# A graph layer's node chunks: rows 13 to 15 of the first three chunks move from VectorE to ScalarE

**Trace summary.** How to read it: one execution, slowest core, us unless ns; L and a number is a source line. 1 busy time by engine, 2 the same in 40 slices (tenths; PEclk the granted TensorE clock), 3 DMA queues, 4 the chain that set the end, 5 groups by cost and what they waited for, 6 DMA issues and landing times.

```text
span 682.2 us, 15181 instructions
## 1 busy us (share of the span) xinstructions
PE 531.5 (78%) x3726; PEld 509.5 (75%) x3726; DVE 562.8 (83%) x2565; ACT 507.3 (74%) x1281; POOL 523.5 (77%) x404
## 2 busy tenths in 40 slices
PE   0348898989889998889889769788988979985500
PEld 0347798979789898779879659788977969975500
DVE  7899999999999999999989779888788798863400
ACT  2268898989989899899888668878768778954200
POOL 5743488888888888888888888888888888888883
PEclk9999979898979799998797798868769795977855
DMA  8677879798979897989797797798778868564331
GB/s 206 144 184 198 229 169 235 178 248 174 243 178 231 186 234 175 248 179 251 178 220 170 151 238 171 154 209 196 158 169 212 185 151 197 110 135 52 38 23 11
DMA packets 259848, 119.68 MB, mean 175 GB/s; under 512 B 236596, under 2 KB 250292, under 8 KB 259764
## 3 DMA queue, kind: packets, MB, share of 16 engines
q1 hardware_dynamic: 211380, 84.44, 48.6%
q0 software_dynamic: 34576, 18.40, 20.9%
q10 hardware_dynamic: 13808, 15.87, 7.7%
HBM read 71.75 MB, written 48.07 MB: 176 GB/s over the span
## 4 chain that ended last, share of the span: by engine, by line
POOL 48%; DVE 17%; issue 13%; PE 10%; ACT 4%; DMA 4%; POOLq 1%; ACTq 0%; DVEq 0%; SPq 0%
POOL out L439 31%; POOL dst_t L413 9%; POOL edge_x L413 8%; DVE stats L738 5%; PE pick_ps L1005 4%; DVE node_out L809 3%; ACT node_out L509 2%; PE sums_ps L1017 1%; PE sums_ps L1018 1%; DVE stats L858 1%; DVE node_out L829 1%; DMA out<-node_out 1%; PE z_ps L1060 1%; DVE final L752 1%; DMA node_x<-in_x 1%
## 5 line engine op out<-in xcount | busy, mean ns | idle before, releaser
L439 POOL DMA_INDIRECT out<-final,scatter_idx x196 | 316.0, 1612 | 59.8 <-issue 59.1
L509 ACT ACTIVATE node_out<-node_x,shift,rstd 128x96 f32<-128x96 f32 x637 | 261.2, 456 | 29.1 <-issue 29.0
L1005 PE MATMUL pick_ps<-onehot,node_out 128*96 x1568 | 182.0, 280 | 91.9 <-ACT node_out L509 90.3
L1005 PEld LDWEIGHTS pick_ps<-onehot,node_out 128*96 128x96 f32 x1568 | 175.9, 195 | 102.2 <-issue 101.9
L738 DVE BATCH_NORM_STATS2 stats<-node_x 128x6 f32<-128x96 f32 x784 | 159.6, 246 | 0.2 <-DMA node_x<-in_x 0.2
L809 DVE TENSOR_TENSOR node_out<-node_out,node_x 128x192 f32<-128x192 f32 x392 | 132.8, 341 | 26.1 <-DMA edge_x<-in_x,src_idx 14.1
L413 POOL DMA_INDIRECT dst_t<-in_x,src_idx x100 | 104.9, 1049 | 54.8 <-issue 28.7
L413 POOL DMA_INDIRECT edge_x<-in_x,src_idx x96 | 100.2, 1044 | 29.3 <-issue 28.4
L1060 PE MATMUL z_ps<-w_src,src_t 97*128 97x192 f32 x392 | 107.4, 357 | 5.0 <-issue 4.1
L1061 PE MATMUL z_ps<-w_dst,dst_t 96*128 96x192 f32 x392 | 100.3, 338 | 0.0
L1062 PE MATMUL z_ps<-w_attr,attr_t 128*128 128x192 f32 x392 | 99.6, 336 | 0.0
(11 more groups left out here) (98 smaller groups left out, 655.3 us busy)
## 6 DMA issues: line engine op xcount, KB each, us to landing
node_x<-in_x SPq DMA_DIRECT2D x48, 768.0 KB
out<-node_out SPq DMA_DIRECT2D x48, 768.0 KB
dst_across<-in_dst_rows ACTq DMA_DIRECT2D x49, 256.0 KB
attr_t<-in_attr_pairs SPq DMA_DIRECT2D x49, 128.0 KB
out<-final,scatter_idx POOLq DMA_INDIRECT x196
low_across<-low_pad ACTq DMA_DIRECT2D x44, 64.0 KB
dst_t<-in_x,src_idx POOLq DMA_INDIRECT x100, 3.6
edge_x<-in_x,src_idx POOLq DMA_INDIRECT x96
```

What stands on the lines that cost most here:

```text
L439: nc.gpsimd.indirect_dma_start(out=out, in_=final[j % FINALS][:, t, :], in_offset=None, out_offset=bass.IndirectOffsetOnAxis(ap=scatter_id ...
L509: last = nc.scalar.activation(node_out[n % NS][:, r, :], node_x[n % NS][:, r, :], ACT.Relu, bias=shift[us][:, c:c + 1], scale=rstd[us][:, ...
L1005: last = nc.tensor.matmul(pick_ps[h][0:D, bass.ds(to[b], WINDOW)], node_out[d % NS][:, h * BLOCKS + b, :], onehot[:, bass.ds(of[b], WINDOW ...
```

**Timings so far.**

- median of three runs: 682.51 us (682.04 to 682.76)
- profiled execution, its own time: 683.96 us
- its span: 682.2 us
- busy: PE, DVE, ACT, POOL: 531.5, 562.8, 507.3, 523.5 us
- chain that ended last: POOL 48%, DVE 17%, issue 13%, PE 10%, ACT 4%, DMA 4%
- `node_out` activations on ACT (L509): 637, mean 456 ns, 261.2 us
- `node_out` multiply-adds on DVE (L829): 147, mean 344 ns, 40.9 us
- granted TensorE clock, mean over the span: 0.856

**Computes.**

```python
h = max(layernorm(x), 0)                                  # x: 100000 x 96, no scale or bias
z = concat([h[src], h[dst], edge_attr])                   # 25000 edges, dst sorted; 96 + 96 + 64 wide
gated = sigmoid(z @ W_e + b_e) * softplus(z @ W_n + b_n)  # 25000 x 96
out = x + h + segment_sum(gated, dst) / max(edge_count, 1)
```

**Modification.** For chunks 0, 1 and 2 ScalarE's last group of rows is 10 to 15 in place of 10 to 12, and DVE leaves out its three multiply-adds and its maximum. The semaphore counts of DVE's part are lowered by three, so that nobody waits for it in those chunks. From chunk 3 on all is as before.

```diff
+ALL_BY_ACT = 3
...
                 if runs_step(n):
-                    norm_nodes(n, u, R - BY_DVE - 3, R - BY_DVE).then_inc(node_norm_done, 1)
+                    norm_nodes(n, u, R - BY_DVE - 3, R if n < ALL_BY_ACT else R - BY_DVE).then_inc(node_norm_done, 1)
...
             def node_sum(d, lo, hi):
                 wait(dve, node_norm_done, d + 1)
-                wait(dve, dve_norm_done, d + 1)
+                wait(dve, dve_norm_done, d + 1 - ALL_BY_ACT)
...
-                if runs_step(n):
+                if runs_step(n) and n >= ALL_BY_ACT:
                     wait(dve, shift_done, k + 1 + LEAD)
...
-                    wait(dve, dve_part_done, n)
+                    wait(dve, dve_part_done, n - ALL_BY_ACT)
                     last.then_inc(dve_part_done, 1)
-                    wait(dve, dve_part_done, n + 1)
+                    wait(dve, dve_part_done, n + 1 - ALL_BY_ACT)
...
                     wait(pe, node_norm_done, d + 1)
-                    wait(pe, dve_norm_done, d + 1)
+                    wait(pe, dve_norm_done, d + 1 - ALL_BY_ACT)
```

**After the run.** About level: a run takes 0.28% more time than it did.

The changed kernel took 685.63 us (median of 29 runs), the kernel before 683.65 us (29 runs, taken beside them). The ratio is 1.0028, with a 95% interval of 1.0017 to 1.0039: about 1.9 us slower, between 1.2 and 2.7 us. Single runs scatter by 1.2 to 1.4 us (standard deviation), so one pair of profiled executions (spans of 682.2 us before and 682.6 us after) can't show the loss at its end. What it shows well are the first 80 us. The forecast started from a median of three runs of the kernel before, 682.51 us; its 29 runs lie 1.1 us higher.

The account below looks back on a forecast made before the run. The prediction saw the first 50 us as a relay between DVE, ScalarE and PE, later GpSimd's scatters waiting for these; 1.08 us in each of chunks 1 and 2, less slack, left 1.3: 682.5 + 1.3 = 683.8 us, range 680.9 to 686.3.

Parts of the forecast that it names:

- Chunk 0: 1.24 us of DVE's part on the chain: Chunk 0: leaving out DVE's part brings the variance 1.24 us forward, the signal to PE about 0.16 us earlier.
- up to 0.6 us of it to be won: First picks, chunk 0: their places may also have been late and come forward too, winning up to 0.6 us.
- a gap of 0.58 us where 0.14 is usual: Chunk 0: first picks started 0.58 us after ScalarE's rows, not 0.14 as later, so their places may have been late.
- Chunks 1 and 2: 1.08 us each, in full, nothing won by DVE.: Chunks 1, 2: three more ScalarE rows delay each group of picks 1.08 us; DVE, waiting for picks afterwards, wins nothing.
- Some tenths of slack: Step of chunk 2's picks: DVE had some tenths of a microsecond of slack before its sums, leaving about 1.3 us.
- GpSimd's scatters wait for the other engines up to about 205 us.: From 60 us on: DVE, ScalarE, PE nearly always busy, scatters wait for them, so most delay reaches the end.
- The strongest rival, a swallowed delay.: GpSimd's chain and DMA waits swallow the later start; 681.0 us with the clock's gain; faster by over 0.2%: 0.15.
- The other half of that rival: A more favourable TensorE clock (0.856 in the mean) and 3.7 us less DVE work win 1.5 us: 681.0 us.

**Why the prediction was right, and where it was off.**

The forecast was a small loss, 683.8 us against 682.5 or 0.2%; measured were 685.63 against 683.65 us, 0.28%. The direction and the mechanism held, one term was sized too small, and one reason for the way to the end was wrong. The whole time of 683.8 us isn't the measure of it: it was added to a median of three runs that lies 1.1 us below that of 29, and the forecast loss of 1.3 us lies just inside the measured 1.2 to 2.7.

**The main cause.** In chunks 1 and 2 ScalarE's six rows in place of three stand between its exponential and its report to PE, which idled 4.33 and 4.76 us for it before the change and 5.37 and 5.80 after. Each of the two groups of picks starts 1.03 to 1.04 us later after the one before it, and the third picks 2.07 us later after the first. The change measured 1.9 us slower (1.2 to 2.7). Two runs pin it down: with the kernel before left as it was and three unused rows added to ScalarE's last group, the kernel took 685.87 us against 683.92, and the picks moved by the same 1.06 and 1.08 us. With the whole change kept but ScalarE's three added rows put ahead of its logarithm, where it had stood idle for over a microsecond, the loss was gone: 683.41 us against 683.92, ratio 0.9997 (0.9982 to 1.0012).

**Chunk 0: 1.24 us of DVE's part on the chain, up to 0.6 us of it to be won.** Right that it lay on the chain up to the variance; that some would arrive was not borne out. The first picks came 0.09 us earlier. PE's own loading of the picks' places was a second gate: 3.6 to 3.7 us from the first load to the picks in all seven kernels, and the first load at 25.0 us before and 24.9 after, although the transfer of the places was issued 1.37 us earlier. The change in chunk 0 alone took 682.90 against 683.92 us, ratio 0.9988 (0.9973 to 1.0004), so nothing that can be told from zero, though the interval holds the forecast 0.6 us too. The prediction had the clue, a gap of 0.58 us where 0.14 is usual, and took the gate to move with DVE.

**Chunks 1 and 2: 1.08 us each, in full, nothing won by DVE.** Right; the second picks started 0.95 us late (forecast 0.5 to 0.9, since some of chunk 0's gain was counted in) and the third 1.98 us late (1.6 to 2.0).

**"Some tenths of slack" in the step of the third picks, leaving 1.3 us: this is the mis-sized term.** The picks of a chunk come in two halves, and DVE adds x behind each. Its sums in that step, in the timeline before (the first one, reached without a wait) and in the one after (the first of each half):

```profile
52.16 0.35 DVE L809 TENSOR_TENSOR node_out<-node_out,node_x 128x192 f32<-128x192 f32 x1
```

```profile
53.46 0.36 DVE L810 TENSOR_TENSOR node_out<-node_out,node_x 128x192 f32<-128x192 f32 x1 [0.50 <-PE pick_ps L1006]
...
56.40 0.36 DVE L810 TENSOR_TENSOR node_out<-node_out,node_x 128x192 f32<-128x192 f32 x1 [1.13 <-PE pick_ps L1006]
```

Behind the first half the slack was there: the first sum came 1.30 us late, just as forecast. The second half took it back: DVE waited another 1.13 us for it, and the statistics of the step came 2.55 us late. In the kernel before DVE went through the whole step without a wait, since the second half of the picks took 1.60 us. In the run with chunk 0 changed alone, whose picks came at the same times (48.62 against 48.53 us), that half took 2.71 us and DVE waited 0.99 us for it. Against that run the change's third picks came 1.89 us late and its statistics 1.47 us, of which its own faster second half (2.32 us against 2.71) explains 0.39: the delay went through in full. The slack in the trace was that execution's luck with TensorE's rate. The measured times, 1.9 us (1.2 to 2.7), don't decide between 1.3 and the full 2.07; the traces do, up to this step.

**"GpSimd's scatters wait for the other engines up to about 205 us."** Wrong. The chain of waits showed other engines up to there, but GpSimd's own waits say that it stands idle by more than its usual 0.3 us for the last time before 78.33 us, for the statistics of step 3, and runs without a break from there. So in these traces the start of the kernel counts in the time by how late that wait ends: 49.7 us behind the first picks before, 52.9 us after the change. What the other engines win or lose behind it shows only if it makes GpSimd wait, which it did in none of the seven.

**The strongest rival, a swallowed delay.** It didn't come about in the median. In the profiled pair it seemed to: 3.14 us late at GpSimd's start, 0.4 us at the end. But its own work was 2.6 us shorter in that execution, and from the last wait to the end the seven profiled executions took 601.1 to 604.7 us, in no relation to how late they started. The other half of that rival, up to 1.5 us won by the clock and by less DVE work, did not show either: in the profiled pair the mean granted clock rose from 0.856 to 0.871 and DVE's busy time fell from 562.8 to 559.9 us, and the median is 1.9 us slower all the same. Open is whether a late start is passed on in full: six added rows in place of three made the third picks 2.14 us later again, but the ratio rose only from 1.0038 to 1.0046, with intervals (1.0023 to 1.0053 and 1.0027 to 1.0066) that hold both the full amount and almost nothing.

**What to carry to other kernels.**

Work that is moved to an engine which idles elsewhere can cost its full time if it lands between two hand-overs; look for the idle stretch of that engine and put it there, as the rows ahead of the logarithm here, whose cost could not be told from zero. Where one queue runs unbroken from some point to the end, find the last real wait before it: the chain of waits may lead through other engines, while the rows of idle time of that queue show the point. A gap that is longer once than elsewhere points to a second gate, and slack read from one execution should be checked in a second before it enters a sum.

**What the runs showed of the hardware.**

TensorE's rate in the first 50 us didn't show in the granted clock. The row of the clock reads 1.00 for both kernels below, in the stretch of the second half of the third picks. The timelines of the kernel before and of the one with chunk 0 changed alone:

```profile
51.99 1.60 PE L1005 MATMUL pick_ps<-onehot,node_out 128*96 x16
```

```profile
52.09 2.71 PE L1009 MATMUL pick_ps<-onehot,node_out 128*96 x16
...
54.94 0.36 DVE L813 TENSOR_TENSOR node_out<-node_out,node_x 128x192 f32<-128x192 f32 x1 [0.99 <-PE pick_ps L1009]
```

And the windows around them, in the same order (length, busy time of PE, its loads, DVE, ACT, POOL, then the granted clock, DMA share, GB/s):

```profile
51.90:53.50 1.60, 1.60 (x19) 1.60 (x18) 1.60 (x9) 1.60 (x5) 0.00 (x0) 1.00 1.23 311
```

```profile
52.00:54.80 2.80, 2.80 (x19) 2.80 (x18) 1.95 (x10) 2.80 (x8) 0.00 (x0) 1.00 0.87 222
```

The same half of a later chunk's picks, in the kernel before, with its window:

```profile
82.89 2.68 PE L1005 MATMUL pick_ps<-onehot,node_out 128*96 x16
```

```profile
83.10:85.50 2.40, 2.40 (x17) 2.40 (x17) 2.40 (x13) 2.11 (x6) 1.93 (x2) 0.50 1.15 345
```

One load of 16 places by PE's sequencer took 1.10 to 1.55 us in the first 60 us, and the way from the first load to the first picks 3.6 to 3.7 us; the table of busy times counts none of it.
